# LSTM layer of a four-layer graph kernel: order of the units, of VectorE's pieces and of the normalisation

**Trace summary.** How to read it: one execution, slowest core, us unless ns; L and a number is a source line. 1 busy time by engine, 2 the same in 40 slices (tenths; PEclk the granted TensorE clock), 3 DMA queues, 4 the chain that set the end, 5 groups by cost and what they waited for, 6 DMA issues and landing times. The chain is left out here.

```text
span 1165.5 us, 16643 instructions
## 1 busy us (share of the span) xinstructions
PE 1061.5 (91%) x5485; PEld 884.8 (76%) x5485; DVE 845.5 (73%) x2098; ACT 589.8 (51%) x1158; POOL 85.0 (7%) x98
## 2 busy tenths in 40 slices
PE   6899999999999999996799887899899899999996
PEld 5777878787778777785688456678878887898796
DVE  6635777676777767668887777677877685876777
ACT  2323545353535252434345773677547745753763
POOL 0002020202011020102000002200010000000000
PEclk9999999999999999997899989999999999999998
DMA  7000000000000000000110100000010010001001
GB/s 190 10 1 1 1 0 0 0 0 0 0 0 0 0 0 0 0 0 1 39 26 0 10 1 1 1 1 1 1 37 1 1 37 1 1 1 37 1 2 36
DMA packets 27556, 12.74 MB, mean 11 GB/s; under 512 B 7152, under 2 KB 26480, under 8 KB 27504
## 3 DMA queue, kind: packets, MB, share of 16 engines
q1 hardware_dynamic: 27504, 12.09, 4.0%
HBM read 7.89 MB, written 4.19 MB: 10 GB/s over the span
## 5 line engine op out<-in xcount | busy, mean ns | idle before, releaser
L872 DVE TENSOR_TENSOR Y<-bank_a,Y 128x512 f32<-128x512 f32 x48 | 33.1, 690 | 87.9 <-PE bank_a L44 87.9
L1596 ACT ACTIVATE Y<-bank_a,gate_bias 128x512 f32<-128x512 f32 (+2 forms) x156 | 76.2, 564 | 20.4 <-PE bank_a L1735 13.9
L745 ACT ACTIVATE Y<-Y,neg_max 128x512 f32<-128x512 f32 x64 | 46.1, 721 | 79.3 <-DVE neg_max L913 77.2
L1596 ACT ACTIVATE Y<-bank_b,gate_bias 128x512 f32<-128x512 f32 (+2 forms) x156 | 75.6, 562 | 14.1 <-PE bank_b L1735 7.9
L1602 ACT ACTIVATE Y<-s_c 128x512 f32<-128x512 f32 (+2 forms) x88 | 45.5, 517 | 72.6 <-DVE s_c L1874 51.2
L169 POOL TENSOR_TENSOR ln_rstd<-ln_var,pow_half 128x8 f32<-128x8 f32 (+1 forms) x24 | 39.4, 1640 | 505.0 <-DVE ln_var L163 505.0
L177 ACT ACTIVATE Y<-X,ln_shift,ln_rstd 128x128 f32 (+1 forms) x128 | 51.0, 481 | 34.9 <-POOL ln_shift L171 34.9
L1892 DVE TENSOR_TENSOR s_h_hi<-Y 128x512 fp32r<-128x512 f32 (+2 forms) x64 | 35.2, 550 | 37.3 <-ACT Y L1602 37.3
L576 PE MATMUL bank_b<-ident,Y 128*128 128x128 f32 x320 | 47.8, 288 | 15.5 <-DVE Y L933 8.3
L576 PE MATMUL bank_a<-ident,Y 128*128 128x128 f32 x384 | 54.5, 278 | 5.6 <-ACT Y L177 2.5
L42 PE MATMUL bank_a<-x_t_hi,R_hi 128*128 128x512 f32 x144 | 57.1, 397 | 0.0
(11 more groups left out here) (416 smaller groups left out, 3266.1 us busy)
## 6 DMA issues: line engine op xcount, KB each, us to landing
X<-in_x_dram SPq DMA_DIRECT2D x16, 256.0 KB, 4.5
out_dram<-X SPq DMA_DIRECT2D x16, 256.0 KB, 2.5
adj_rows<-in_adj_dram SPq DMA_DIRECT2D x1, 1024.0 KB, 5.9
Y<-in_L_gnn_Whh_dram SPq DMA_DIRECT2D x1, 768.0 KB, 8.1
w_raw<-in_L_gnn_W_dram SPq DMA_DIRECT2D x2, 128.0 KB, 2.2
wg_raw<-in_L_gnn_Wg_dram SPq DMA_DIRECT2D x2, 64.0 KB, 2.1
bg_raw<-in_L_gnn_bg_dram SPq DMA_DIRECT2D x2, 64.0 KB, 2.9
w_raw<-in_L_gnn_w_dram SPq DMA_DIRECT2D x1, 64.0 KB, 5.1
```

The source lines that it names most:

```text
L745: act.activation(probs[:, nt, :], scores[:, nt, :], ACT.Exp, bias=neg_max[:, b, nt:nt + 1], scale=-1.0, accum_out=row_sum[:, b, nt:nt + 1] ...
L1596: act.activation(dst, src, ACT.Tanh if g == CELL else ACT.Sigmoid, bias=gate_bias[:, p - 1, g:g + 1]).then_inc(s.gates_read, 1)
```

**Starting point.**

| what | value |
|---|---|
| time, median of 3 | 1167.93 us (1165.65 to 1171.28) |
| the profiled execution, time and span | 1167.46 us and 1165.5 us |
| busy over the span | PE 1061.5 us (91%), DVE 845.5 us (73%), ACT 589.8 us (51%) |
| 738 to 770 us: last convolutions and first LSTM units of turn 0 | PE 26.37 of 32 us, DVE 19.48, ACT 24.11, clock 0.95 |
| 845 to 876 us: the same of turn 1 | PE 28.90 of 31 us, DVE 23.08, ACT 14.11, clock 0.94 |
| 876 to 915 us: middle of the LSTM of turn 1 | PE 38.89 of 39 us, DVE 30.39, ACT 30.16, clock 1.00 |
| 915 to 952 us: its p = 4 units and what follows | PE 33.13 of 37 us, DVE 27.49, ACT 24.04, clock 0.95 |
| 1060 to 1165.5 us: turn 3 | PE 92.98 of 105.5 us, DVE 75.86, ACT 57.28, clock 0.93 |
| first gates of an LSTM on ScalarE, turns 0, 1, 3 | 754.35, 862.25, 1077.24 us |
| first cell product of p = 4, turns 0, 1, 2, 3 | 814.40, 922.61, 1030.16, 1133.09 us |

**Computes.**

```python
h = jnp.maximum(_layernorm(x, axis=-1), 0.0)
x = x + L3(h, adj, ...)

def L3(x, adj, Wg0, bg0, Wg1, bg1, Wih, Whh, bih, bhh):
    h = relu(einsum('ts,bsh->bth', adj, x @ Wg0 + bg0))
    h = relu(einsum('ts,bsh->bth', adj, h @ Wg1 + bg1))
    Bv, Tv, Hd = h.shape
    for p in range(1, 5):                # windows of p rows, one LSTM for each p
        nw = Tv // p
        wins = h[:, :nw * p, :].reshape(Bv * nw, p, Hd)
        last = lstm_last(Wih[p - 1], Whh[p - 1], bih[p - 1], bhh[p - 1], wins)
        idx = jnp.arange(nw) * p + (p - 1)
        h = h.at[:, idx, :].set(last.reshape(Bv, nw, Hd))
    return h

# one step: g = x_t @ Wih.T + h @ Whh.T + bias; i, f, gg, o = split(g)
#           c = sigmoid(f) * c + sigmoid(i) * tanh(gg); h = sigmoid(o) * tanh(c)
```

**Patch.** The order of the units becomes s0, s1, s0, s1 from the first unit on; before, each stream had its two units of p = 1 together. FILL has other places, always ahead of a unit of the same stream, and the last turn has no products in their stead (before, it had keep_warm, 10 products of 128 columns, 20 in the records). VectorE issues the cell product of the other stream's unit, where that is a first step, between h and the remainder lo. The statistics of the layer norm two turns ahead are cut in 12 pieces between cell and h of units 6 to 17 of ORDER. The normalisation and the split of the next turn's input, which ScalarE and VectorE did two turns ahead among the LSTM's units, stand beside the convolutions of the turn before it.

```diff
     CONV = 8
     AGG_0, ROWS, AGG_1, FEATURES = 0, 2, 4, 6
     HI_FIRST = 3
-    NORMALISE_AT, SPLIT_AT = (5, 6), 8
-    FILL = {(1, 2): (1, 0), (0, 4): (0, 0), (1, 4): (1, 1), (0, 7): (0, 1)}
-    WARM = 10
+    STATISTICS = range(6, 18)
+    FILL = {(0, 2): 0, (0, 4): 1, (1, 4): 0, (1, 7): 1}
     CLASSES = 12
     SLOTS = -(-N // CLASSES)
     HALF = CLASSES * SLOTS // 2
...
             return unit[0] == 2 and unit[1] == 1
 
         UN = len(UNITS)
-        FIRST_PASS = 2
-        ORDER = [(s, n) for s in streams for n in range(FIRST_PASS)] + [(s, n) for n in range(FIRST_PASS, UN) for s in streams]
-        drained_before = {(of, n + 1): b for (_, n), (of, b) in FILL.items()}
+        ORDER = [(s, n) for n in range(UN) for s in streams]
         later = [n for n, unit in enumerate(UNITS) if unit[1] > 0]
 
         def bank_of(s, f):
...
                     act.activation(s.f.hi[:, :, :, :], s.rows[:, :, :, :], ACT.Relu).then_inc(s.f_hi, 1)
 
                 def normalise(s, u, part):
-                    act.wait_ge(s.x_done, PAIR * (u - 2) + 1 if u > 1 else 1)
+                    act.wait_ge(s.x_done, PAIR * (u - 1) + 1)
                     act.wait_ge(s.ln.has_shift, u + 1)
                     half = len(s.ln.tiles) // 2
                     for t in range(part * half, (part + 1) * half):
...
                     act.activation(classes_of(part(s.by_class), 0), grouped(as_f32(part(s.h))[:, 0, :, :].rearrange("p b n -> p (b n)")),
                                    ACT.Copy).then_inc(s.evens, 1)
 
-                def turn(u, ahead, further):
+                def turn(u, ahead):
                     for s in streams:
                         relu(s, u, 0, lambda b: s.h1.hi[:, b, :, :].rearrange("p k d -> p (k d)"))
                     s0, s1 = streams
+                    if ahead:
+                        normalise(s0, u + 1, 0)
+                        normalise(s0, u + 1, 1)
                     agg(s0, u, AGG_1, 1)
+                    if ahead:
+                        normalise(s1, u + 1, 0)
                     agg(s1, u, AGG_1, 1, (0,))
+                    relu(s0, u, 1, lambda b: spread(s0.h.hi, b))
+                    if ahead:
+                        normalise(s1, u + 1, 1)
+                    agg(s1, u, AGG_1, 1, (1,))
+                    if ahead:
+                        split_input(s0, u + 1)
+                    relu(s1, u, 1, lambda b: spread(s1.h.hi, b))
+                    if ahead:
+                        split_input(s1, u + 1)
                     if u == 0:
-                        normalise(s0, 1, 0)
-                        normalise(s0, 1, 1)
-                    relu(s0, u, 1, lambda b: spread(s0.h.hi, b))
-                    agg(s1, u, AGG_1, 1, (1,))
-                    if u == 0:
-                        normalise(s1, 1, 0)
-                        normalise(s1, 1, 1)
-                        split_input(s0, 1)
-                    relu(s1, u, 1, lambda b: spread(s1.h.hi, b))
-                    if u == 0:
-                        split_input(s1, 1)
                         for s in streams:
                             act.wait_ge(s.has_pads, 4)
                     for s, n in ORDER:
...
                         if n == 3:
                             copy_evens(s, u, lo_of)
                         if ahead and (s.number, n) in FILL:
-                            of, b = FILL[s.number, n]
-                            agg(streams[of], u + 1, AGG_0, 0, (b,))
-                        if further and n in NORMALISE_AT:
-                            normalise(s, u + 2, NORMALISE_AT.index(n))
-                        if further and n == SPLIT_AT:
-                            split_input(s, u + 2)
+                            agg(s, u + 1, AGG_0, 0, (FILL[s.number, n],))
 
                 def norm_y(js):
                     for j in js:
...
                     for s in streams:
                         agg(s, 0, AGG_0, 0, (b,))
                 for u in range(GROUPS):
-                    turn(u, u + 1 < GROUPS, u + 2 < GROUPS)
+                    turn(u, u + 1 < GROUPS)
 
             @block.gpsimd
             def _(pool):
...
                         users = [k for k in range(n) if g in gates_of(UNITS[k][1])]
                         if users and (p == 1 or t > 0 or g == OUTPUT):
                             pe.wait_ge(s.gates_read, READS * u + before[users[-1]] + gates_of(UNITS[users[-1]][1]).index(g) + 1)
-                        if ahead and g == FORGET and (s.number, n) in drained_before:
-                            pe.wait_ge(s.drained, 4 * (u + 1) + drained_before[s.number, n] + 1)
+                        if ahead and g == FORGET and (s.number, n - 1) in FILL:
+                            pe.wait_ge(s.drained, 4 * (u + 1) + FILL[s.number, n - 1] + 1)
                         if p == 1:
                             split_matmul(pe, out_x(g), w_x(g), x, True, True).then_inc(s.gates_full, 1)
                         elif t > 0:
...
                             last = pe.transpose(s.banks[b][:, k * P:(k + 1) * P], s.h_full[:, c:c + P], ident[:, :])
                         last.then_inc(s.out_filled, 1)
 
-                def fill(at, u, n, ahead):
-
-                    of, b = FILL[at.number, n]
-                    s = streams[of]
+                def fill(s, u, n):
+
                     users = [k for k in range(n) if FORGET in gates_of(UNITS[k][1])]
                     if users:
                         pe.wait_ge(s.gates_read, READS * u + before[users[-1]] + gates_of(UNITS[users[-1]][1]).index(FORGET) + 1)
-                    if ahead:
-                        conv_input(s, u + 1, b)
-                    else:
-                        keep_warm(pe, bank_of(s, AGG_0), ident, WARM)
+                    conv_input(s, u + 1, FILL[s.number, n])
 
                 def turn(u, ahead):
                     s0, s1 = streams
...
                     conv_h1(s1, u, (1,))
                     by_features(s1, u)
                     for s, n in ORDER:
-                        if (s.number, n) in FILL:
-                            fill(s, u, n, ahead)
+                        if ahead and (s.number, n) in FILL:
+                            fill(s, u, n)
                         lstm_step(s, u, n, ahead)
                     for s in streams:
                         pe.wait_ge(s.gates_read, READS * (u + 1))
...
                     dve.wait_ge(s.added, len(later) * u + later.index(n) + 1)
                     dve.tensor_tensor(c, c, s.gates[:, CELL, 0:width], ALU.add).then_inc(s.has_c, 1)
 
-                def lstm_h(s, u, n):
+                def lstm_h(s, u, n, between=None):
                     unit = UNITS[n]
                     p, t, _, _ = unit
                     width = width_of(unit)
...
                     dve.tensor_tensor(hi, tc_w, o_w, ALU.mult).then_inc(s.h_hi, 1)
                     dve.wait_ge(s.h_hi, UN * u + n + 1)
                     dve.tensor_tensor(tc, tc, o, ALU.mult).then_inc(s.has_h, 1)
+                    if between:
+                        lstm_cell(between[0], u, between[1])
                     dve.wait_ge(s.has_h, UN * u + n + 1)
                     dve.tensor_tensor(lo, tc_w, as_f32(hi), ALU.subtract).then_inc(s.h_lo, 1)
 
...
                     relu_rest(s, u, 0, lambda b: s.h1.hi[:, b, :, :].rearrange("p k d -> p (k d)"),
                               lambda b: s.h1.lo[:, b, :, :].rearrange("p k d -> p (k d)"))
 
+                def statistics_piece(u, i):
+
+                    s, part = streams[i // 6], i % 6
+                    ln, pair = s.ln, pair_of(s, u)
+                    if part == 0:
+                        dve.wait_ge(ln.has_shift, u)
+                    if part < 4:
+                        apart(dve, passed)
+                        for t in (2 * part, 2 * part + 1):
+                            k, b = ln.tiles[t]
+                            last = dve.bn_stats(ln.stats[:, t, :], ln.tile(X, pair, k, b))
+                        if part == 3:
+                            last.then_inc(ln.has_stats, 1)
+                        return
+                    if part == 4:
+                        dve.wait_ge(ln.has_stats, u + 1)
+                    apart(dve, passed)
+                    for t in range(4 * (part - 4), 4 * (part - 3)):
+                        last = dve.bn_aggr(ln.mv[:, t, :], ln.stats[:, t, :])
+                    if part == 5:
+                        last.then_inc(ln.has_mv, 1)
+
+                def statistics_end(s, u):
+                    ln = s.ln
+                    dve.wait_ge(ln.has_mv, u + 1)
+                    dve.tensor_scalar(ln.neg_mean[:, :], ln.mv[:, :, 0], -1.0, None, ALU.mult)
+                    dve.tensor_scalar(ln.var[:, :], ln.mv[:, :, 1], LN_EPS, None, ALU.add).then_inc(ln.has_var, 1)
+
                 def turn(u, ahead, further):
                     s0, s1 = streams
-                    if further:
-                        statistics(s0, u + 2)
```

(31 more changed lines are left out.)

**Estimate beforehand.** TensorE, nearly full in the last four turns, was taken as the bound, with VectorE and ScalarE handing a chain to each other. 17 + 5 + 2 + 3 - 4 = 23 us off 1167.9 gives 1145 us, 8 in 10 between 1131 and 1161.

**After the run.** Run time went down by 1.2%.

The changed kernel took 1153.32 us, the median of 5 (1152.21 to 1155.55), against 1167.93 us (1165.65 to 1171.28): ratio 0.9875, 95% interval 0.9852 to 0.9897, 14.6 us faster. The profiled execution is the slowest of the five, 1155.55 us with a span of 1153.6 us, so the two traces differ by 11.9 us and not by 14.6.

What follows compares the result with a forecast made beforehand.

Steps and rivals of the forecast that it cites:

- the first fill: Before the first two-step unit: a fill in TensorE's hole may end its products' half rate, 1 to 2 us more a turn.
- 2 + 3 - 4 = 1: Splits and statistics gain 2 us, dropping the last turn's clock-keeping products 3 us; ScalarE's splits and normalising cost 4 us.
- The first pass: LSTM's head, four turns: next cell product under the tanh wait, 3 us less a turn; with the fill 17 us in all.
- The prediction's bound: Last four turns: TensorE's products add to about 99 of 107.9 us a turn, so at most 9 us can go.
- The last fill: TensorE's 2.25 us wait for the aggregate's remainder: the fill covers the chain, about 2 us in three turns, 5 us.
- the splits out of VectorE's tail, with statistics under the waits for tanh: Splits of 1.22 us leave VectorE's tail in two turns and statistics go under tanh waits: 2 us gained.
- The last turn without its clock-keeping products: Last turn: four blocks of 20 products, 2.23 us each, go; VectorE's chain takes over, so 3 us gained.
- splitting before the gates and normalising beside the convolutions: ScalarE splits before gates in turns 1 and 2, about 1 us each; normalising may delay an aggregate: 4 us lost.
- The strongest way to the slower side: Before each LSTM: ScalarE's normalising and splitting delay aggregates and relus, TensorE stands still, then runs slow: 1177 us; slower 0.04.

**Why the prediction held, and where its steps were off.**

The prediction was 1145 us from 23 us of gain, with a range of 1131 to 1161 us; the kernel took 1153.3 us, a gain of 14.6 us. The direction and the range held, the likeliest value did not, and the range held in part by luck, as large errors of both signs met.

The words in what follows: a turn takes both streams through the convolutions and the LSTM, and p is the number of steps of the LSTM that is computed; the first pass is the four units of p = 1 at the head of each turn's LSTM; a fill is a convolution of the next turn that TensorE computes between two units, in the bank of the forget gate; its result, the aggregate, is taken out of that bank by ScalarE (high part) and VectorE (remainder) before the bank can be used again; the early cell product is the first VectorE product of the other stream's next unit, issued ahead of the remainder of h.

The main cause of the outcome: the kernel gets faster because TensorE stands still less in the first pass and in front of p = 4 and because the side work of ScalarE and VectorE no longer stands among the LSTM's units, and it gets faster by only 14.6 us because one part of the change, the early cell product behind the first pass, makes TensorE stand still again. Adding the parts one after the other to the kernel before (1167.6 us, and 1167.9 us beside the second row), each time good to about 2 us:

| part added | time, us | gain, us | in the prediction, us |
|---|---|---|---|
| the units of the two streams alternate in the first pass, with the early cell product there | 1162.4 | 5.2 | 17, with the first fill |
| the fills in their new places | 1155.3 | 7.1 | 5 |
| statistics in pieces, normalisation and split beside the convolutions, no clock-keeping products | 1142.3 | 13.0 | 2 + 3 - 4 = 1 |
| early cell product also at the first steps of p = 2, 3 and 4 | 1153.3 | -11.0 | none |

The last part costs because at p = 2 and p = 3 VectorE executes the early product, which waits 1.24 or 1.02 us for ScalarE's gates of the other stream, and the remainder of h before the remainder of the aggregate. TensorE needs the bank of the forget gate and stands for 3.5 and 1.5 us a turn. With only the aggregate's remainder put ahead of the early product the kernel took 1139.4 us, 13.9 us less than the change.

1. The first pass: about 2.9 us on VectorE for each unit, 3 us less a turn, and with the clock and the fill in TensorE's hole 4 to 5 us, 17 us in all. The shortening was right: the pass is 3.5 us shorter a turn, 14.2 us in all, and the half clock in it is gone (0.89 to 0.92 before, 1.00 after). The step that failed is to book it in full. With the first pass alone changed the kernel became 5.2 us faster: the stage was 13.2 us shorter and the next one 8.5 us longer, as TensorE was busy 41.8 of 41.9 us there in turn 2. The fill in the hole gave back part of that, and the two together brought 12.3 us where 22 were booked. The prediction's bound, that TensorE's products take about 99 us of a turn and at most 9 us can come out, was good: with the aggregate's remainder ahead, turns 0 and 1 take 99.7 us. But it was not applied to single stages.

2. The early cell product had no cost in the sum. Behind the first pass it is issued three times a turn, at the first steps of p = 2, 3 and 4, and the first two times it stands in front of an aggregate that TensorE waits for. The order of VectorE's instructions behind the early product was the missing term: 11 to 14 us.

3. The last fill, 5 us in three turns, and the splits out of VectorE's tail, with statistics under the waits for tanh, 2 us. The p = 4 stages of the three turns with fills got 10.5 us shorter (28.08, 29.39, 27.24 to 24.77, 24.76, 24.63 us). Both causes were right in kind: the hole of 2.25 us is down to 0.25, and with only the first pass and the places of the fills changed these stages are 27.2 us in the two turns that keep the splits, 25.0 us in the one that has none. That is 2.2 us for each of the two turns, more than the 2 us in all.

4. The last turn without its clock-keeping products, 3 us. It took 78.25 us from first cell to whole h against 78.76 before, so 0.5 us, in a trace of the slowest of the five executions. TensorE lost 80 products there, but its granted clock was 0.61 from 1097 to 1105 us and 0.66 from 1119 to 1124 us. With the clock-keeping products put back the kernel took 1155.6 us, no difference that the intervals show; and a kernel with the same last turn and without them took 74.6 us for it, so that the 3 us stand or fall with the clock.

5. Against the change, splitting before the gates and normalising beside the convolutions, 4 us. From the last whole h to the next first cell passed 0.7 us more in two of the three turns, 1.4 us in all, and there ScalarE's split does stand right before the gates. ScalarE's normalising also held up an aggregate beside the convolutions: in turn 1 it was begun only at 844.60 us, when the normalising ended, and the next one, 2.8 us of products behind it, at 845.80 us, so it was about 1.6 us late, and in turn 2 the same. But TensorE needed it only at 848.87 us and was busy 21.8 of the 21.8 us of this stretch, so nobody waited. The prediction weighed only where these pieces went and hardly where they came from. Out of the LSTM of turns 0 and 1 they no longer stand between gates: with the first pass and the fills alone changed, the stage from p = 2 to p = 4 takes 46.5 and 44.9 us in these turns and 42.3 us in turn 2, which has no such pieces; with the pieces moved it takes 42.4 and 42.3 us. Moved pieces and left-out products together brought 13.0 us where 1 was booked, the largest error of the sum; the share of each piece was not measured. It made up for more than half of what items 1 and 2 lack, and that was not foreseen. The strongest way to the slower side, that TensorE stands still before the LSTM, did not come about: the new hole came in the middle of it, by an order on VectorE.

The Trainium skill, "TensorE: Matmul & The Clock Gate", in Part 2, "Step-by-step: what each phase is for", says that matmuls stay in program order and only weight loads are pulled ahead. The trace agrees: at 771.09 us TensorE had stood 3.59 us for one gate of stream 0, and the products of stream 1's next unit came behind it, at 776.94 us, although ScalarE had read stream 1's gates by 769.7 us.

**What to carry to other kernels.**

When a wait is filled with an instruction of another stream, ask what that instruction waits for, and who waits for what now stands behind it; anything that frees a buffer for the bounding engine goes ahead of it. Before a shortened stage is booked as gain, look at how full the bounding engine is in the stage that follows: here 13.2 us became 5.2. Ask of work that is moved not only what it will hold up in its new place, but what it held up in the old one. And a piece of the bounding engine's work, like the fills, is best put where that engine stands still anyhow (7.1 us here).

**What was not expected of the hardware.**

Holes of the same length did not always cost the clock. In the changed kernel TensorE stood 3.59, 3.50 and 3.50 us at the same place of turns 0, 1 and 2; the granted clock of the 5.3 us behind each (the column before the last two) was 0.68, 1.00 and 0.68:

```profile
771.10:776.40 5.30, 5.30 (x16) 4.20 (x17) 1.91 (x3) 0.81 (x2) 0.00 (x0) 0.68 0.00 0
876.40:881.70 5.30, 5.27 (x23) 4.31 (x24) 2.55 (x4) 2.39 (x5) 0.00 (x0) 1.00 0.00 0
980.20:985.50 5.30, 5.30 (x16) 4.21 (x17) 1.89 (x3) 0.82 (x2) 0.00 (x0) 0.68 0.00 0
```

From the first cell product of p = 2 to that of p = 4 these turns took 47.12, 45.54 and 47.11 us, so the half clock of 1.2 GHz cost about 1.5 us. It was no accident of one execution: with the clock-keeping products back in the last turn, which changes nothing in these three, they took 47.09, 45.55 and 47.11 us.

The Trainium skill, "TensorE: Matmul & The Clock Gate", Part 1, "Wait — 56ns, not 53.3ns?", gives the start-to-start time of a product of 512 columns as 427 ns at the slow and 216 ns at the full level. The chain here has 0.43 us, which agrees, and 0.23 us, which is longer, and the measured value is what counts.

The last turn shows the spread: from the first cell product of p = 2 to the last whole h it took 66.6 us in the changed kernel's trace and 62.9 us in that of the kernel with the aggregate's remainder ahead, which differs from it only in the turns before.
